# One program block for the first layer and attention, with 14 products over zeros ahead of the first adapter product

### Which function is being tuned?

```python
# layer 0
w = weight[adapter_ids]
y = jnp.einsum('bsi,boi->bso', x, w)
gate_logits = jnp.einsum('bsd,ed->bse', y, gate_w)
weights, selected = jax.lax.top_k(gate_logits, 2)      # softmax over the two
result = jnp.einsum('bsd,od->bso', y, base_w) + base_b
low = jnp.einsum('bsd,erd->ebsr', y, lora_A)
x = x + result + 2.0 * jnp.einsum('ebsr,eor,bse->bso', low, lora_B, w_full)
# layer 1: attention of x, then the feed-forward
q, k, v = x @ Wq.T, x @ Wk.T, x @ Wv.T                 # q and k: rmsnorm, then rope
scores = jnp.einsum('bqhd,bkhd->bhqk', q, k_all) * SCALE
probs = jax.nn.softmax(jnp.where(valid, scores, -1e30), axis=-1)
o = jnp.einsum('bhqk,bkhd->bqhd', probs, v_all).reshape(bsz, seqlen, HQ * D) @ Wo.T
x = x + ffn(o)
```

### Which lines change?

Layer 0 no longer has a block of its own. It is set up inside attention, in the same block, and hands back pieces of its work as functions that attention calls: the last pieces of sequence 7 run inside unit 0. Its buffers now lie in tiles of attention, in PSUM too. TensorE makes unit 0's query projection behind step 6 and its key and value projection inside step 7, and 14 products over a zeroed tile stand in front of the first adapter product. SyncE reads the page numbers of unit 0 before it waits for the adapter product, and loads unit 1's keys behind the masks. ScalarE waits for the last store of x1T inside unit 0, and GpSimd zeroes `yacc` behind unit 0.

```diff
-def layer0(nc, t, dram, keep):
-    with ExitStack() as ctx:
+def layer0(nc, ctx, t, dram, keep, own, bank, b_kv, b_q, b_y, b_o):
...
-        block = ctx.enter_context(nc.Block())
...
# SyncE, end of layer 0
         next_x(B - 2, 0)
-            sp.wait_ge(s_ids, 32)
-            sp.wait_ge(s_y, B - 1)
-            sp.wait_ge(s_stT, 32)
-            for u in range(2):
-                load_x1T(sp, dram, keep, u, u)
-            load_k(nc, sp, t, keep, 0, 0, page_numbers(nc, keep, 0), 0, NPP)
-            next_x(B - 1, 1)
-            load_k(nc, sp, t, keep, 1, 1, page_numbers(nc, keep, 1), 0, NPP)
-            sp.wait_ge(s_mst, 16)
+        sp.wait_ge(s_stT, 32)
+        for u in range(2):
+            load_x1T(sp, dram, keep, u, u)
+        sp.wait_ge(s_ids, 32)
+        numbers = page_numbers(nc, keep, 0)
+        sp.wait_ge(s_y, B - 1)
+        load_k(nc, sp, t, keep, 0, 0, numbers, 0, NPP)
+        next_x(B - 1, 1)
+        sp.wait_ge(s_mst, 16)
...
# GpSimd
+        G.memset(own["mask"][:, 0], 0.0).then_inc(s_zero, 1)
...
+        for n in range(B):
+            step(n, n % 2)
+            if n == 2:
+                row_table()
+            if n == B - 3:
+                pool.wait_ge(s_y, B - 1)
+                load_v(nc, pool, t, keep, 0, 0)
+                load_v(nc, pool, t, keep, 1, 1)
...
# VectorE
+            gates(n, None if n == 0 else 1 - slot, rotate_q if n == B - 1 else None)
...
+        schedule(step)
+        rotate_k()
+        finish_k()
+        x1T_parts(B - 2)
+        return (lambda: low_parts(B - 1)), (lambda: finish(B - 1, 1)), (lambda: x1T_parts(B - 1)), (lambda: dve.wait_ge(s_mst, 16))
...
# ScalarE
+            if n == B - 1:
+                own_parts()
             act.wait_ge(s_gate, 8 * n + 2)
             A.activation(ex[:, :], diff[:, :], ACT.Exp).then_inc(s_exp, 1)
             chunk_hi(n, slot)
...
+            if n == B - 2:
+                cached_hi()
...
+        def last_x1():
+            store_x1(B - 1)
+            x1T_hi(B - 1)
+
+        def last_store():
+            store_x1T(B - 1)
+            act.wait_ge(s_stT, 16 * B)
+
+        return (lambda: store_x1T(B - 2)), (lambda: low_parts(B - 1)), last_x1, last_store
...
# TensorE
             if n < B - 1:
                 adapter(n + 1)
+            else:
+                project_kv()
...
             if n > 0:
                 x1_turn(n - 1)
+            if n == B - 2:
+                project_q()
+
+        pe.wait_ge(s_zero, 1)
+        for _ in range(14):
+            PE.matmul(b_q[:, :], own["mask"][:, 0, 0:128], own["mask"][:, 0, 0:512], start=True, stop=True)
         adapter(0)
         pe.wait_ge(s_ident, 16)
         schedule(step)
+        return (lambda: low_turn(B - 1)), (lambda: low_out(B - 1, 1)), (lambda: x1_turn(B - 1))
...
# attention, SyncE
+            first_sync(sp)
             load_mask(sp, 0, 0)
             load_mask(sp, 1, 1)
+            load_k(nc, sp, t, keep, 1, 1, page_numbers(nc, keep, 1), 0, NPP)
+            sp.wait_ge(s_ws, B - 1)
             load_w(B, 0)
+            sp.wait_ge(s_ws, B)
             load_w(B + 1, 1)
-            sp.wait_ge(keep["s_stT"], 16 * B)
...
# attention, TensorE
                 scores(u, (0, 1))
+                if rest:
+                    rest[1]()
                 if n != "last":
                     project_kv(u + 1, 1 - par)
                 scores(u, (2, 3))
+                if rest:
+                    rest[2]()
                 if n != "last":
                     project_q(u + 1, 1 - par)
...
-            project_kv(0, 0)
-            project_q(0, 0)
+            rest = first_tensor(pe, lambda: project_kv(0, 0), lambda: project_q(0, 0))
             turn(0, 0)
-            unit(0, 0, "first")
+            rest[0]()
+            unit(0, 0, "first", rest)
...
# attention, ScalarE
+                if rest:
+                    rest[0]()
+                    rest[1]()
                 for h in range(REP):
+                    if rest and h == 2:
+                        rest[2]()
                     act.wait_ge(s_nb, 4 * u + h + 1)
                     A.activation(P[:, h], P[:, h], ACT.Exp, bias=nb[:, h:h + 1], scale=rstd[:, par, h:h + 1],
                                  accum_out=den[:, h:h + 1]).then_inc(s_ex, 1)
...
+                if rest:
+                    rest[3]()
                 if more:
                     loads(u, par)
...
# attention, VectorE
+                if rest:
+                    rest[3]()
                 biggest(0)
                 biggest(1)
                 bias(0)
                 bias(1)
+                if rest:
+                    rest[0]()
+                    rest[1]()
...
                 biggest(3)
                 bias(3)
+                if rest:
+                    rest[2]()
...
# attention, GpSimd
-            G.memset(yacc[:, :, :], 0.0).then_inc(s_ya, 1)
...
+            first_gpsimd(pool)
...
             unit(0, 0, "first")
+            batches_done(pool)
+            G.memset(yacc[:, :, :], 0.0).then_inc(s_ya, 1)
...
-        layer0(nc, t, dram, keep)
         attention(nc, t, dram, keep)
```

More of the change, by code:

```diff
@@ new lines, in layer0, with sb, sem, borrowed @@
+def layer0(nc, ctx, t, dram, keep, own, bank, b_kv, b_q, b_y, b_o):
+    def sb(name, shape, dt=F32):
+        return ctx.enter_context(nc.sbuf_tensor(name, shape, dt))
+    def sem(name):
+        return ctx.enter_context(nc.semaphore(name))
+    ident, rope, yacc = keep["ident"], keep["rope"], keep["yacc"]
+    wg_hi, wg_lo, wg_raw = keep["wg_hi"], keep["wg_lo"], keep["wg_raw"]
+    NLG = E0 * R0 + E0
+    seq_i = sb("seq_i", [128, B], I32)
+    seq_f = sb("seq_f", [128, B])
+    pos = sb("pos", [128, B])
+    tok = sb("tok", [128, 1])
+    invf = sb("invf", [128, 64])
+    normw = [own["krot_a"], own["krot_b"]]
+    keyno = own["bc"][0:B].rearrange("p s h -> p (s h)")
+    seq_ci = sb("seq_ci", [B, 1], I32)
+    pages = sb("page_no", [128, B], I32)
+    pages_f = sb("page_f", [128, B])
+    row_in = sb("row_in", [128, 1])
+    seq_c = sb("seq_c", [B, 1])
+    ids = sb("ids", [1, B], I32)
+    scratch = own["P"][:, :, :].rearrange("p h n -> p (h n)")
+    NA = B * 64
+    ang = scratch[:, 0:NA].rearrange("p (b n) -> p b n", b=B)
+    turn = scratch[:, NA:2 * NA].rearrange("p (b n) -> p b n", b=B)
+    wrap = scratch[:, 2 * NA:3 * NA].rearrange("p (b n) -> p b n", b=B)
+    red = [scratch[:, (3 + c) * NA:(4 + c) * NA].rearrange("p (b n) -> p b n", b=B) for c in range(2)]
+    mask = scratch[0:B, 0:NKEY // 2].bitcast(BF16)
+    assert NKEY // 2 <= NA
+    trig = [own[name][:, :, :].rearrange("p h (b n) -> p (h b) n", n=64) for name in ("rot_a", "rot_b")]
+    w_raw = [keep["raw"], own["adapter"][:, 0:KT], own["adapter"][:, KT:2 * KT]]
+    def borrowed(at, n):
+        return [w[:, WCOLS + at:WCOLS + at + KT * n].rearrange("p (k n) -> p k n", k=KT) for w in (wg_hi, wg_lo)]
+    base_hi, base_lo = borrowed(0, D)
+    yT_hi, yT_lo = borrowed(KT * D, 128)
+    base_raw = keep["base_raw"]
+    lg_raw = own["junk"][:, :, :].rearrange("p h n -> p (h n)")[:, 0:KT * NLG].rearrange("p (k n) -> p k n", k=KT)
+    lg_hi, lg_lo = borrowed(KT * D + KT * 128, NLG)
+    lb_hi, lb_lo = [w.rearrange("p k n -> p (k n)") for w in borrowed(KT * D + KT * 128 + KT * NLG, D // KT)]
+    lowT_hi, lowT_lo = [w.rearrange("p k n -> p (k n)") for w in borrowed(KT * D + KT * 128 + KT * NLG + D, 128 // KT)]
+    xT_raw = [own["adapter"][:, 2 * KT + i].rearrange("p (k n) -> p k n", k=KT) for i in range(3)]
+    y = yacc[:, 0]
+    xb = yacc[:, 1:3]
+    x_raw = yacc[:, 3:5]
+    bias = yacc[:, 5]
+    low = yacc[:, 6, 0:E0 * R0]
+    lb_raw = yacc[:, 7]
+    v8 = sb("v8", [128, 8])
+    i8 = sb("i8", [128, 8], U32)
+    i8f = sb("i8f", [128, 8])
+    iota8 = sb("iota8", [128, E0])
+    diff = sb("diff", [128, 1])
+    ex = sb("ex_l0", [128, 1])
+    den = sb("den_l0", [128, 1])
+    pr = sb("pr", [128, 1])
+    wf = sb("wf", [128, E0])
+    x1T = base_raw[:, 0:2].bitcast(F32R).rearrange("p a (k n) -> p a k n", k=KT)
+    x1 = base_raw[:, 2]
+    p_y = b_kv
+    p_yT = bank[0][:, 0:512].rearrange("p (k n) -> p k n", k=KT)
+    p_r = [bank[1][:, 0:512], b_y]
+    p_lg = b_o[:, 0:256]
+    p_t = bank[0][:, 512:640]
+    p_t_last = b_o[:, 256:384]
+    wb = bank[0][:, 768:768 + E0]
+    p_x = bank[1][:, 512:1024].rearrange("p (k n) -> p k n", k=KT)
+    p_x_last = b_o[:, :].rearrange("p (k n) -> p k n", k=KT)
+    s_tick_sp, s_tick_dve = sem("l0_tick_sp"), sem("l0_tick_dve")
+    s_tick_pool = sem("l0_tick_pool")
+    s_ang = sem("l0_ang")
+    s_const = sem("l0_const")
+    s_ids = sem("l0_ids")
+    s_ident = sem("l0_ident")
+    s_zero = sem("l0_zero")
+    s_pages = sem("l0_pages")
+    s_rows = sem("l0_rows")
+    s_base = sem("l0_base")
+    s_low_w = sem("l0_low_w")
+    s_bias = sem("l0_bias")
+    s_w = [sem("l0_w0"), sem("l0_w1"), sem("l0_w2")]
+    s_w0 = [sem("l0_w0_front"), sem("l0_w0_back")]
+    s_x = [sem("l0_x0"), sem("l0_x1")]
```

(242 more changed lines are left out.)

518 lines of the change are left out of this document (111 added, 407 removed).

### What does the profiler show before the change?

The page is one execution under the profiler, slowest core; times in us unless marked ns, Lnnn a source line. Parts: engine busy times, 40 slices in busy tenths (PEclk is TensorE's granted clock), DMA queues, the critical chain, the costliest instruction groups (busy, mean ns, idle before and its releaser), DMA issues. The chain is left out here.

```text
span 1286.9 us, 32538 instructions
## 1 busy us (share of the span) xinstructions
PE 1236.0 (96%) x7128; PEld 1065.8 (83%) x7128; DVE 863.7 (67%) x2201; ACT 681.5 (53%) x1888; POOL 722.5 (56%) x810
## 2 busy tenths in 40 slices
PE   5995999999999999999999999999999999999697
PEld 3764888888888888888888888888888888888586
DVE  4562776776667777677666777677766667777265
ACT  3221555665555555566555555556665555555221
POOL 1234666666666666666666666666666666665100
PEclk8996999999999999999999999999999999999799
DMA  8953334444433343443344334334334433332201
GB/s 273 312 163 93 99 105 111 111 107 108 112 111 91 103 110 103 111 111 109 105 112 109 97 99 111 103 111 111 110 104 112 112 102 92 110 105 65 73 26 41
DMA packets 216634, 143.30 MB, mean 111 GB/s; under 512 B 163859, under 2 KB 177052, under 8 KB 216612
## 3 DMA queue, kind: packets, MB, share of 16 engines
q1 hardware_dynamic: 191332, 77.31, 24.2%
q10 hardware_dynamic: 20160, 48.96, 10.7%
q0 software_dynamic: 5120, 16.78, 4.5%
HBM read 134.43 MB, written 8.53 MB: 111 GB/s over the span
## 5 line engine op out<-in xcount | busy, mean ns | idle before, releaser
L887 ACT ACTIVATE P<-P,nb,rstd 128x640 f32<-128x640 f32 x256 | 235.3, 920 | 332.0 <-DVE nb L982 325.7
L976 DVE CUSTOM_DVE_ANT_0 P<-bank,mask 128x640 f32<-128x640 f32 x256 | 211.0, 825 | 123.2 <-PE bank L781 113.2
L872 ACT ACTIVATE pT_hi<-bank 128x512 fp32r<-128x512 f32 x320 | 179.9, 614 | 103.4 <-PE bank L800 103.4
L958 DVE TENSOR_TENSOR pT_lo<-bank,pT_hi 128x512 fp32r<-128x512 f32 x320 | 201.6, 676 | 1.8 <-ACT pT_hi L872 1.8
L800 PEld LDWEIGHTS bank<-ident,P 128*128 128x128 f32 x1280 | 147.4, 141 | 38.5 <-ACT P L887 21.5
L800 PE MATMUL bank<-ident,P 128*128 128x128 f32 x1280 | 175.1, 276 | 3.1 <-ACT P L887 3.1
L1072 POOL TENSOR_TENSOR oT_lo<-oT,oT_hi 128x512 fp32r<-128x512 f32 x64 | 82.5, 1289 | 138.8 <-ACT oT_hi L876 138.8
L807 PE MATMUL b_o<-pT_hi,v_hi 128*128 128x512 f32 x320 | 137.9, 431 | 1.7 <-DVE pT_lo L958 1.7
L759 PE MATMUL b_q<-wg_hi,xT 128*128 (+1 forms) x512 | 138.9, 393 | 0.0
L927 DVE TENSOR_TENSOR rot_a<-b_q,rope 128x512 f32<-128x512 f32 x64 | 44.3, 692 | 129.8 <-ACT junk L857 129.8
L807 PE MATMUL b_o<-pT_lo,v_hi 128*128 128x512 f32 x320 | 126.2, 394 | 0.0
(11 more groups left out here) (188 smaller groups left out, 2659.9 us busy)
## 6 DMA issues: line engine op xcount, KB each, us to landing
xT<-x1T_dram ACTq DMA_DIRECT2D x62, 512.0 KB, 4.2
wg_raw<-in_wg SPq DMA_DIRECT2D x71, 320.0 KB, 4.2
raw<-in_kT SPq DMA_DIRECT2D x1024, 16.0 KB
bc<-rden_dram SPq DMA_DIRECT2D x64, 256.0 KB, 3.2
mask<-mask_dram ACTq DMA_DIRECT2D x62, 160.0 KB, 4.3
w_raw<-in_loraT SPq DMA_DIRECT2D x5, 1024.0 KB, 6.6
x1T_dram<-base_raw ACTq DMA_DIRECT2D x8, 512.0 KB, 3.0
xT_raw<-in_xT SPq DMA_DIRECT2D x8, 256.0 KB, 7.0
```

The source lines that it names most:

```text
L872: A.activation(pT_hi[:, k % NPT], bank[(k % 4) // 2][:, 512 * (k % 2):512 * (k % 2) + 512], ACT.Copy).then_inc(s_pth, 1)
L887: A.activation(P[:, h], P[:, h], ACT.Exp, bias=nb[:, h:h + 1], scale=rstd[:, par, h:h + 1], accum_out=den[:, h:h + 1]).then_inc(s_ex, 1)
L958: V.tensor_tensor(pT_lo[:, k % NPT], bank[(k % 4) // 2][:, 512 * (k % 2):512 * (k % 2) + 512], pT_hi[:, k % NPT].bitcast(F32), ALU.subtrac ...
L976: V.tensor_tensor_reduce(out=halves(P[:, h]), in0=bank[h % 2][:, :].rearrange("p (t n) -> p t n", t=2)[:, :, 0:NKEY // 2], in1=halves(mask ...
```

### How long did it take before?

| | |
|---|---|
| median of the timed runs | 1287.12 us |
| the profiled execution, its own time | 1288.7 us |
| its span in the profile | 1286.9 us |
| TensorE (PE) busy | 1236.0 us, 96% |
| VectorE (DVE) busy | 863.7 us, 67% |
| GpSimd (POOL) busy | 722.5 us, 56% |
| ScalarE (ACT) busy | 681.5 us, 53% |

### What was expected?

TensorE was taken to bound attention and most of layer 0. From 1287.1 us, less 16.5 for the earlier turn and 2 for the clock, plus 6.5 given back, it forecast about 1275 us, range 1269 to 1281.

### Faster or slower?

The kernel now needs 0.92% less time.

The changed kernel took 1274.88 us, the median of 4 runs (1274.04 to 1275.53), beside 1286.79 us for the kernel before (1285.32 to 1287.8, 4 runs). The ratio is 0.9908, with a 95% interval of 0.9891 to 0.9925: 12 us faster, where 1275 was forecast. The profiled execution took 1274.62 us, with a span of 1272.8 us.

What follows compares the result with a forecast made beforehand.

Steps and rivals of the forecast that it cites:

- the barrier's wait goes: Handover from layer 0 to attention: in one block, TensorE's 9.13 us wait at the barrier is gone.
- SyncE's key loads for unit 1: End of layer 0's block: it can't end before SyncE has issued these loads, 94.42 to 103.97; TensorE waits 9.13 us.
- The step to the turn: Start of unit 0: turn near 100.5 instead of 117.09, some 16.5 us earlier.
- The step on what is given back: Unit 0: sequence 7's tail and above all ScalarE's wait for the last x1T store, together 6.5 us lost.
- a better clock: Unit 0: TensorE's better granted clock saves about 2 us more.
- the gain at the rounding of P: Unit 0: rounding of P comes 12 us earlier and, with TensorE busy without a gap, reaches the end.
- ScalarE's wait for the last store of x1T: Unit 0, before rounding the transposed P: ScalarE waits 3.0 us to landing plus the store's issue.
- sequence 7's tail: Unit 0: adds 1.3 us of TensorE and about 1.5 us on ScalarE between the exponentials.
- the 14 products over zeros: Start of layer 0: can quicken the first adapter product (6.14 us), but are given no gain, within 1 us.

### Why was the prediction right in its total, and where its steps missed?

The main cause of the 11.9 us is the handover from layer 0 to attention. TensorE stood 9.13 us at the barrier between the two blocks and then made unit 0's projections alone, and the turn of unit 0 (the transposes of its rotated key and queries) came at 117.09 us. In one block it comes at 98.49 us. Two parts make this up. With one block, but the projections behind layer 0's last step again, the kernel took 1279.21 us beside 1287.21, 8.0 us less, with an interval of 4.8 to 10.6. The overlap of the projections with steps 6 and 7 is worth another 4.5 us by the medians: with it, and without the products over zeros, the kernel took 1274.67 us on the same chip. Without the overlap TensorE waited 2.54 us in step 7, and in the one execution that was traced the clock fell behind this wait and the turn came 9.3 us later than in the changed kernel. So which part is the larger is clear for the medians only. Most of the first part doesn't need one block: with the three blocks kept, and only GpSimd's row table and gathers of values and SyncE's key loads moved, the kernel took 1281.51 us beside 1287.08, 5.6 us less.

- The forecast that the barrier's wait goes and that this reaches the end was right. The 11.1 us gained by unit 1's first scores are 12.2 us at the start of the feed-forward.
- The forecast named SyncE's key loads for unit 1 as what held the barrier. This step failed. With those loads moved out of the block and nothing else changed, TensorE still waited 9.10 us and the kernel took 1288.22 us. GpSimd's row table and its two late gathers of values held it: with them alone moved forward the wait was 7.45 us and the time 1285.07; with both moved it was 3.48 us and 1281.51. The row of the profile read "PEq" and named no engine. The forecast took the engine whose last issue ended nearest, 1.3 us before the block opened, and passed over GpSimd, whose last gather ended 3.4 us before. It didn't harm the sum, because the change moves both.
- The step to the turn was sized too small: 16.5 us forecast, 18.6 measured. Step 7's products ended at 96.07 and not near 97, and GpSimd began the norms at 95.28, not near 98.
- The step on what is given back was sized too small as well, and the two errors nearly cancelled. That is luck. Forecast were 2 us saved by a better clock and 6.5 us lost, 4.5 net; from the turn to unit 1's first scores the changed kernel needs 28.88 us where 21.40 were needed, 7.5 net. The clock is where it missed. TensorE waits 2.43 us at the new turn, and the scores behind it run at a granted clock of 0.51, as slow as before (0.73 us for each pair of products in both). Of the 2 us only some 0.65 came, in the next key and value projection (1.05, 0.88 and 0.64 us became three times 0.64).
- The forecast let the gain at the rounding of P, 12 us, reach the end whole. The rounding came 13.4 us earlier, but unit 1's first scores only 11.1 us earlier: behind the new wait of 4.54 us TensorE runs 5.1 us at a granted clock of 0.50. The forecast had no term for these 2.3 us.
- That ScalarE's wait for the last store of x1T gives back some was right: with this wait behind unit 0, TensorE's idle time fell to 2.52 us and 3.0 us came back by unit 1; the timed median fell to 1272.52 us. The rest of the longer unit 0 fits sequence 7's tail: TensorE waits 1.53 us for its low-rank rest, and its products and transposes stand in unit 0 too. It was not taken out by itself, so its price is not shown.
- That the 14 products over zeros bring nothing was right. They make the first adapter product 2.4 us shorter (6.03 to 3.67 us), but VectorE waits for the load of the norm weights until 21 us. Without the 14 products the kernel took 1274.67 us beside 1274.88.

### What carries over to other kernels?

At a barrier look at the last instruction of every engine, not at the one that ended latest: an engine whose gathers end 2 us earlier can still be what holds it. Move the loads that the next stage needs away from the last step before any rewrite; here this alone brought 5.6 us, where the whole change brought 12. When the last pieces of a stage are pushed into the next one, find the wait for a store that comes along, and put it where its engine has nothing urgent behind it; here a wait of 4.5 us on TensorE was paid for again by 2.3 us of lower clock behind it.

### What did the runs show of the hardware that was not expected?

- A block opened 2.9 and 3.4 us behind the end of GpSimd's last gather, but 0.5 us behind SyncE's last load issue and 0.4 us behind ScalarE's last store issue. What GpSimd does in those 3 us the trace doesn't show.
- The granted clock is given as 1.00 for the first 20 us of the kernel before, while the weight loads of its first adapter product stand 0.86 us apart up to 11.80 and those of the second 0.43 us. So the clock's column doesn't show the slow start. The products over zeros stand 0.43 us apart (1.97, 2.39, 2.82 in the changed kernel). The Trainium skill gives, in "TensorE: Matmul & The Clock Gate", section "Back-to-back issue gap", the number of columns divided by 1.2 GHz for the spacing at the lower level, 0.427 us for 512 columns; this agrees.
- The load of the norm weights, which no run changed, let VectorE go on between 20.5 and 22.5 us in the eight profiles, and the second transpose of y stood between 29.95 and 32.00. So up to 2 us of a comparison between two profiles can come from the start.
- Behind TensorE's wait of 2.43 us at the turn the granted clock was 0.51, and behind its wait of 2.54 us in step 7, in the run without overlap, it was 0.50 until 97. At that place of the kernel before the wait was 1.47 us, and the same products (87.60 to 92.50) ran at 1.00.
